# A decoder layer on eight cores: undivided exponentials mixed on four column groups, with the reciprocals spread by a small matmul

**Profiler page.** The page is one execution under the profiler, slowest core; times in us unless marked ns, Lnnn a source line. Parts: engine busy times, 40 slices in busy tenths (PEclk is TensorE's granted clock), DMA queues, the critical chain, the costliest instruction groups (busy, mean ns, idle before and its releaser), DMA issues.

```text
span 97.6 us, 1469 instructions; the slowest of 8 cores (93.9 to 97.6 us)
## 1 busy us (share of the span) xinstructions
PE 81.1 (83%) x532; PEld 64.5 (66%) x532; DVE 53.7 (55%) x136; ACT 44.9 (46%) x116; POOL 37.3 (38%) x42
## 2 busy tenths in 40 slices
PE   6777979998839668638999999999998999998900
PEld 4466969765538456427678887897985888796500
DVE  0044736699969995999334043033055348869450
ACT  5253321498996299505053818375516012651040
POOL 5200002079019904990000770569998000460000
PEclk9999999999999999996699999999999999999996
DMA  2999999999999993000000000000000000000002
GB/s 33 302 251 276 311 326 282 336 346 349 348 336 361 329 321 110 5 0 0 0 0 0 0 0 0 7 0 0 0 0 0 0 0 7 0 0 0 0 0 54
DMA packets 2774, 11.44 MB, mean 117 GB/s; under 512 B 400, under 2 KB 528, under 8 KB 1872
## 3 DMA queue, kind: packets, MB, share of 16 engines
q1 hardware_dynamic: 2768, 11.36, 36.7%
HBM read 11.23 MB, written 0.13 MB: 116 GB/s over the span
## 4 chain that ended last, share of the span: by engine, by line
PE 49%; DVE 21%; DMA 12%; ACT 11%; issue 2%; SPq 2%; ACTq 0%; DVEq 0%
PE bank L286 12%; DMA wq_sb<-wq 12%; PE bank L215 5%; DVE probs_sb L642 5%; PE bank L327 4%; PE bank L428 4%; PE bank L407 4%; PE bank L396 4%; PE bank L303 4%; ACT junk_sb L545 3%; DVE fn_sb L716 3%; DVE neg_max_sb L634 2%; DVE wv_hl_sb L677 2%; ACT probs_sb L497 2%; ACT fn_hl_sb L487 2%
## 5 line engine op out<-in xcount | busy, mean ns | idle before, releaser
L215 PE MATMUL bank<-zeros_sb 128*128 128x256 bf16 x106 | 14.2, 292 | 0.9 <-DVE zeros_sb L680 0.9
L286 PE MATMUL bank<-fn_hl_sb,xwk_hl_sb 128*128 128x512 f32 x48 | 14.2, 438 | 0.8 <-issue 0.8
L215 PEld LDWEIGHTS bank<-zeros_sb 128*128 128x128 bf16 x106 | 10.9, 105 | 3.2 <-DVE zeros_sb L680 0.9
L286 PEld LDWEIGHTS bank<-fn_hl_sb,xwk_hl_sb 128*128 128x128 f32 x48 | 9.2, 202 | 3.1 <-issue 1.2
L819 POOL TENSOR_TENSOR wv_hl_sb<-wv_sb,wv_hl_sb 128x512 fp32r<-128x512 f32 x4 | 5.7, 1444 | 13.7 <-ACT wv_hl_sb L487 13.7
L864 POOL TENSOR_TENSOR xk_sq_sb<-xk_sq_sb 128x512 f32<-128x512 f32 x3 | 3.8, 1276 | 15.2 <-ACT xk_sq_sb L514 15.2
L642 DVE TENSOR_SCALAR probs_sb<-probs_sb,rden_sb 128x128 f32<-128x128 f32 (+1 forms) x16 | 9.1, 612 | 0.3
L318 PE MATMUL bank<-x_hl_sb,wk_hl_sb 128*128 128x256 f32 x48 | 7.1, 298 | 1.8 <-ACT x_hl_sb L487 1.8
L819 POOL TENSOR_TENSOR xwk_hl_sb<-xwk_sb,xwk_hl_sb 128x512 fp32r<-128x512 f32 x4 | 5.3, 1340 | 8.1 <-ACT xwk_hl_sb L487 8.1
L318 PEld LDWEIGHTS bank<-x_hl_sb,wk_hl_sb 128*128 128x128 f32 x48 | 6.2, 189 | 2.8 <-ACT x_hl_sb L487 2.5
L497 ACT ACTIVATE probs_sb<-bank,neg_max_sb 128x128 f32<-128x128 f32 (+1 forms) x16 | 6.6, 422 | 3.1 <-DVE neg_max_sb L634 3.1
(11 more groups left out here) (147 smaller groups left out, 167.8 us busy)
## 6 DMA issues: line engine op xcount, KB each, us to landing
first_sb<-first SPq DMA_DIRECT2D x4, 384.0 KB, 6.1
rows_sb<-rows SPq DMA_DIRECT2D x1, 1152.0 KB, 24.0
wq_sb<-wq SPq DMA_DIRECT2D x1, 1024.0 KB, 11.3
wv_sb<-wv SPq DMA_DIRECT2D x1, 1024.0 KB, 14.3
fn_sb<-ctx_rows SPq DMA_DIRECT2D x1, 1024.0 KB, 17.1
xwk_sb<-xwk SPq DMA_DIRECT2D x1, 1024.0 KB, 19.3
wo_sb<-wo SPq DMA_DIRECT2D x1, 1024.0 KB, 21.8
xwq_sb<-xwq SPq DMA_DIRECT2D x1, 1024.0 KB, 26.4
```

Source lines behind the costliest of these rows:

```text
L215: pe.matmul(dst[:, 0:2 * P], zeros[:].to_broadcast([P, P]), zeros[:].to_broadcast([P, 2 * P]), start=True, stop=True)
L286: ins = pe.matmul(x_bank[f % 2][:], w_hl["xwk"][:, s, k, f * P:(f + 1) * P], fn_hl[:, m, k], start=(i == 0), stop=(i == len(steps) - 1))
```

**Starting point.**

| | before |
|---|---|
| time, two runs | 99.05 and 105.97 us (median 102.51) |
| profiled execution | 99.72 us |
| its span on the slowest core (core 3) | 97.6 us |
| spans of the eight cores | 93.9 to 97.6 us |
| busy: TensorE / VectorE / ScalarE / GpSimd | 81.1 / 53.7 / 44.9 / 37.3 us |
| shares of the chain that ended last | PE 49%, DVE 21%, DMA 12%, ACT 11% |

**Reference program.**

```python
# x (2, 256, 512), ctx (2, 512, 512); 32 heads of 16
q = (x @ Wq.T + bq)  # and k, v likewise, split into heads
scores = einsum('bhqd,bhkd->bhqk', q, k) / sqrt(16)        # causal mask
att = softmax(scores, axis=-1)
out = einsum('bhqk,bhkd->bhqd', att, v)
x = layernorm(x + out @ Wo.T + bo)
x = layernorm(x + cross_attention(x, ctx))   # RMS-normed context, Q and K
x = layernorm(x + ffn(x))                    # quantized, gate/up/down
```

**Patch.** The exponentials are no longer divided: they are transposed and multiplied with v as they come from ScalarE. Per chunk, VectorE puts the reciprocals of the row sums into a matrix (`shares`: row = (query, head), column = query), and two small matmuls against a 0/1 matrix of the constants spread them over the features and queries of the chunk. The mixed values are multiplied with them where bv was added before; bv now goes onto v itself, for which it is loaded as rows. The product with v is cut in twelve matmuls per chunk, on four column groups of 32 features (two heads) each, which read only the columns of their two heads, for six matmuls on two groups. Both value copies are on VectorE. Some tiles share storage with k_t.

```diff
             def turn_probs(n):
-                pe.wait_ge(done["probs"], n + 1)
+                pe.wait_ge(done["exp"], n + 1)
...
-            def mix(n):
-                c, q = n // PER_CHUNK, n % PER_CHUNK
-                if q == 0 and c:
-                    pe.wait_ge(done["attn"], c)
-                pe.wait_ge(done[("turned_even", "turned_odd")[n % 2]], n // 2 + 1)
-                f = slice(n * QROWS, (n + 1) * QROWS)
-                sums = pv_bank[q * QROWS:(q + 1) * QROWS, 0:2 * P].rearrange("p (h n) -> p h n", h=2)
-                pt = probs_t[:, n % 2]
-                pe.matmul(sums[:, 0], v[:, 0, f], pt[:, 0:LOW], start=True, stop=True)
-                pe.matmul(sums[:, 1], v[:, 0, f], pt[:, LOW:LOW + P], start=True, stop=False)
-                ins = pe.matmul(sums[:, 1], v[:, 1, f], pt[:, LOW + P:LOW + HIGH], start=False, stop=True)
+            def mix(c):
+                if c:
+                    pe.wait_ge(done["attn"], c)
+                pe.wait_ge(done["shares"], c + 1)
+                for q in range(PER_CHUNK):
+                    pe.matmul(pv_bank[q * QROWS:(q + 1) * QROWS, P:P + TQ], of_head, shares[:, c % 2, q].rearrange("p h i -> p (h i)"),
+                              start=True, stop=True)
+                pe.wait_ge(done["turned_even"], c + 1)
+                pe.wait_ge(done["turned_odd"], c + 1)
+                pairs = [(q, a, slice((2 * q + a) * 2 * HD, (2 * q + a + 1) * 2 * HD)) for a in range(2) for q in range(PER_CHUNK)]
+                def part(t, h, place, start, stop):
+                    for q, a, r in pairs:
+                        f = slice(c * P + r.start, c * P + r.stop)
+                        pt = probs_t[:, (c * PER_CHUNK + q) % 2, place].rearrange("p (i e) -> p i e", e=QH)[:, :, 2 * a:2 * a + 2]
+                        ins = pe.matmul(pv_bank[r, h * TQ:(h + 1) * TQ].rearrange("p (i e) -> p i e", e=2), v[:, t, f], pt,
+                                        start=start, stop=stop)
+                    return ins
+                part(0, 0, slice(0, LOW), True, True)
+                part(0, 1, slice(LOW, LOW + P), True, False)
+                part(1, 1, slice(LOW + P, LOW + HIGH), False, True).then_inc(done["mixed"], 1)
...
 # TensorE's order: mix(c) stands where the second quad of the chunk was mixed (chunk 2: after cross_keys(0, 1, 2))
...
 # ScalarE
-            act.wait_ge(done["v_summed"], 2)
-            copy(v[:, 1], v_bank[1][:]).then_inc(done["v_act"], 1)
...
 # VectorE
-            def normalise_probs(n):
-                dve.wait_ge(done["exp"], n + 1)
-                own(dve.reciprocal(rden[:, n], den[:, n]))
-                for half, place in enumerate((slice(0, LOW), slice(LOW, LOW + HIGH))):
-                    p = probs[:, n % 4, place]
-                    ins = dve.tensor_scalar(p, p, rden[:, n, half:half + 1], None, ALU.mult)
-                ins.then_inc(done["probs"], 1)
+            def shares_of(c):
+                n = slice(c * PER_CHUNK, (c + 1) * PER_CHUNK)
+                dve.wait_ge(done["exp"], n.stop)
+                own(dve.reciprocal(rden[:, n], den[:, n]))
+                if c >= 2:
+                    dve.wait_ge(done["mixed"], c - 1)
+                dve.tensor_tensor(shares[:, c % 2].rearrange("p q h i -> p (q h) i"),
+                                  of_query.unsqueeze(1).to_broadcast([P, PER_CHUNK * KT, HALF]),
+                                  flat(rden[:, n]).unsqueeze(2).to_broadcast([P, PER_CHUNK * KT, HALF]), ALU.mult)\
+                   .then_inc(done["shares"], 1)
...
             def select_heads(c):
-                own(dve.tensor_tensor(own_sums[:], pv_bank[:, 0:2 * P].rearrange("p (t e) -> p t e", e=QH),
-                                      sel.unsqueeze(1).to_broadcast([P, TQ, QH]), ALU.mult))
+                own(dve.tensor_tensor(own_sums[:], pv_bank[:, 0:2 * TQ].rearrange("p (t e) -> p t e", e=2),
+                                      own_head.unsqueeze(1).to_broadcast([P, TQ, 2]), ALU.mult))
                 own(dve.tensor_reduce(attn_raw[:], own_sums[:], AX, ALU.add))
-                dve.tensor_scalar(attn[:, c], twice(attn_raw[:]), cols[:, BV + c:BV + c + 1], None, ALU.add).then_inc(done["attn"], 1)
+                dve.tensor_tensor(attn[:, c], twice(attn_raw[:]), twice(pv_bank[:, P:P + TQ]), ALU.mult).then_inc(done["attn"], 1)
+            def values(t):
+                dve.wait_ge(done["v_summed"], t + 1)
+                dve.tensor_tensor(v[:, t], v_bank[t][:], bv_rows, ALU.add).then_inc(done["v"], 1)
...
-            normalise_probs(0)
-            normalise_probs(1)
-            normalise_probs(2)
-            dve.wait_ge(done["v_summed"], 1)
-            dve.tensor_copy(v[:, 0], v_bank[0][:]).then_inc(done["v_dve"], 1)
+            shares_of(0)
+            shares_of(1)
+            dve.wait_ge(loaded["x_bo"], 16)
+            values(0)
+            values(1)
...
-            normalise_probs(3)
             score_max(4)
             score_max(5)
             select_heads(0)
             context_low(0)
             context_low(1)
             score_max(6)
-            normalise_probs(4)
+            score_max(7)
+            shares_of(2)
             context_low(2)
             select_heads(1)
-            normalise_probs(5)
-            score_max(7)
             context_low(3)
-            normalise_probs(6)
-            normalise_probs(7)
+            shares_of(3)
             select_heads(2)
             select_heads(3)
```

More of the change, by code:

```diff
@@ L48 @@
 START_BUSY, SOFTMAX_BUSY, QUANT_BUSY, INNER_BUSY = 17, 16, (38, 8, 3), 24
-COLUMNS = 8
-BQ, BK, BV, XBK, XBQ, QNW, KNW, FNW = (KC * i for i in range(COLUMNS))
+COLUMNS = 7
+BQ, BK, XBK, XBQ, QNW, KNW, FNW = (KC * i for i in range(COLUMNS))
 def decoder_core(nc, a, out):
@@ L76, in decoder_core @@
         cols = sb("cols", [COLUMNS * KC])
-        consts = sb("consts", [P + QH])
+        consts = sb("consts", [P + QH + 2 + HALF + QROWS])
         mask_b, ident, ident_b, ones_d = sb("mask_b", [P], BF16), sb("ident", [P]), sb("ident_b", [P], BF16), sb("ones_d", [P])
         spread_b = sb("spread_b", [HALF, QH], BF16)
-        sel = consts[:, P:P + QH]
+        sel, own_head = consts[:, P:P + QH], consts[:, P + QH:P + QH + 2]
+        of_query = consts[:, P + QH + 2:P + QH + 2 + HALF]
+        of_head = consts[:, P + QH + 2 + HALF:P + QH + 2 + HALF + QROWS]
         sel_scaled = sb("sel_scaled", [QH])
@@ L86, in decoder_core @@
         probs, probs_t = sb("probs", [4, LOW + HIGH]), sb("probs_t", [2, LOW + HIGH])
-        own_sums, attn_raw, attn = sb("own_sums", [TQ, QH]), sb("attn_raw", [TQ]), sb("attn", [KC, 2, TQ])
+        own_sums, attn_raw, attn = sb("own_sums", [TQ, 2]), sb("attn_raw", [TQ]), sb("attn", [KC, 2, TQ])
         neg_max, den, rden = (sb(n, [QUADS, 2]) for n in ("neg_max", "den", "rden"))
+        shares = sb("shares", [2, PER_CHUNK, KT, HALF])
         junk = sb("junk", [D], BF16)
@@ L106, in decoder_core @@
         x_rows_hl, ident_r = sb("x_rows_hl", [2, D], F32R), sb("ident_r", [P], F32R)
-        x_bo, x3b = sb("x_bo", [2, D]), sb("x3b", [D], BF16)
-        x_rows, bo_rows = x_bo[:, 0], x_bo[:, 1]
+        x_bo, x3b = sb("x_bo", [3, D]), sb("x3b", [D], BF16)
+        x_rows, bo_rows, bv_rows = (x_bo[:, i] for i in range(3))
         x2_t = sb("x2_t", [KC, TQ])
-        xq_w, xq_sq = (sb(n, [KC, 2, TQ]) for n in ("xq_w", "xq_sq"))
+        xq_w, xq_sq = sb("xq_w", [KC, 2, TQ]), k_t[:, 2:4].rearrange("p c l -> p (c l)").rearrange("p (k w t) -> p k w t", k=KC, w=2)
         prob_t = sb("prob_t", [ST, 2, TQ])
         quant, quant_t = sb("quant", [D], BF16), sb("quant_t", [KC, 2, TQ], F32R)
-        gated = sb("gated", [I], parts=TQ)
+        gated = k_t[0:TQ, 0]
         inter, qi, qi_t = sb("inter", [I], BF16, TQ), sb("qi", [I], BF16, TQ), sb("qi_t", [IC, TQ], F32R)
@@ L150, in decoder_core @@
         done = sems("zeros eps sel mask x_hi x_lo wk_hi wk_lo wv_hi wv_lo_dve wv_lo_pool xwk_hi xwk_lo "
-                    "k_summed k_act k_dve q_summed q v_summed v_dve v_act scored max exp probs turned turned_even turned_odd mixed attn "
+                    "k_summed k_act k_dve q_summed q v_summed v scored max exp shares turned turned_even turned_odd mixed attn "
                     "rms fn fn_w fn_turned fn_hi fn_lo xk_summed xk xk_sq xk_ss kappa_summed kappa qkw x_bo x_bo_hi x_bo_lo "
@@ L240, in turn_probs @@
                 ins.then_inc(done["turned"], 1)
-            def mix(n):
-                c, q = n // PER_CHUNK, n % PER_CHUNK
-                if q == 0 and c:
+            def mix(c):
+                if c:
                     pe.wait_ge(done["attn"], c)
-                pe.wait_ge(done[("turned_even", "turned_odd")[n % 2]], n // 2 + 1)
-                f = slice(n * QROWS, (n + 1) * QROWS)
-                sums = pv_bank[q * QROWS:(q + 1) * QROWS, 0:2 * P].rearrange("p (h n) -> p h n", h=2)
-                pt = probs_t[:, n % 2]
-                pe.matmul(sums[:, 0], v[:, 0, f], pt[:, 0:LOW], start=True, stop=True)
```

(43 more changed lines are left out.)

**Outcome.**

| | before | after |
|---|---|---|
| all runs | 99.03 to 105.97 us, median 100.66 (10) | 93.37 to 98.27 us, median 94.16 (11) |
| profiled execution | 99.72 us | 93.58 us |
| its span on the slowest core | 97.6 us (core 3) | 91.4 us (core 7) |
| spans of the eight cores | 93.9 to 97.6 us | 89.7 to 91.4 us |
| VectorE busy / TensorE busy | 53.7 / 81.1 us | 46.7 / 78.8 us |

The account below looks back on a forecast made before the run. It took the kernel as bound by a relay of short steps between VectorE, ScalarE and TensorE. 2.3 + 2.2 + 0.85 - 0.6 = 4.75 us, plus about 0.7, 5.4 in all, takes 99.4 to 94.0 us; range 91.0 to 98.3.

Parts of the forecast that it names:

- the division on VectorE's relay: Eight divisions of the exponentials (L642) leave VectorE; two of them stand on the chain at 2.40 and 2.41 us.
- First division: It holds up the next chunk's score maxima, and behind them ScalarE's queue with the context copies; all about 2.3 us earlier.
- TensorE's gap before the second division: From 39.5 to 44.2 us TensorE is busy for 2.51 of 4.70 us; filling that gap gives about 2.2 us.
- The clock: Behind that gap the granted clock is 0.63; full clock would save some 1.7 us, of which half is counted.
- The mixing: Two spreading and twelve mixing matmuls per chunk for six: 0.2 us more on average, about three chunks on chain, 0.6 us.
- the shorter head sums: Halved head sums on VectorE, counted with chunk 2 no longer stalled within about 0.7 us gained.
- the rest: Remainder of the relay, from shorter head sums and chunk 2 no longer stalled: about 0.7 us gained.
- The feared case: 14 small matmuls don't overlap: 2 us more per chunk on TensorE, 8 us against 5 gained, 102 us; slower: 0.05.

**Why the prediction came out right, and which step of it missed.**

It forecast 94.0 us (91.0 to 98.3), faster with 0.84; measured were 94.16 us in the median and 0.942 of the time of before. The main cause was seen rightly, but the closeness of the number is partly luck: of the terms one had the wrong sign, one was cut by an effect that wasn't seen, and on the slowest core the misses nearly cancel.

In what follows the first stretch runs from the start of VectorE's scaling of the context to the first cross keys, the second from there to the output projection; an undisturbed core is one without a half-clock spell there and without a stretched bias step.

**The main cause, the division on VectorE's relay: right, and shown from both sides.** The prediction said that two divisions of 2.4 us each stand on the chain and that the score maxima, ScalarE's queue and TensorE come earlier without them. With only the division left out of the kernel before, the two stretches together fell from 22.73 to 19.28 us on undisturbed cores, and the time to 0.976 (0.960 to 0.991). With the division put back into the changed kernel the time was 99.57 to 101.40 us, that of the kernel before, so the gain is gone with it. In one wording it went too far: from 27.8 to 44.2 us TensorE doesn't wait throughout, it is busy for 12.82 of the 16.40 us on the slowest core of before and waits in gaps between.

**First division, 2.3 us: right in itself, less in the changed kernel.** Left out alone, it shortened the first stretch from 11.72 to 9.47 us, 2.25 us. In the changed kernel the stretch is 10.00 us, 1.72 us less than before, and 0.56 us of these are the packed mixing's (below); on the slowest core (11.12 us) only 0.60 us arrived. The prediction overlooked that ScalarE, rid of the value copy, frees GpSimd's weight splitting earlier (0.57 us behind the start of the scaling, for 1.05), and that VectorE's scaling beside it takes 3.70 us instead of 2.69. With GpSimd held back the scaling took 1.67 us and the stretch 8.11 us.

GpSimd is also behind the price of the division, as far as the trace tells (no run held GpSimd back in the kernel before). Two divisions, of the same two shapes, took 2.40 us where GpSimd worked beside them and 0.55 us where it stood idle until 37.82 us; the kernel before, core 3:

```profile
28.86 4.00 POOL L819 TENSOR_TENSOR xwk_hl_sb<-xwk_sb,xwk_hl_sb 128x512 fp32r<-128x512 f32 x3 [4.41 <-ACT xwk_hl_sb L487]
37.15 0.55 DVE L642 TENSOR_SCALAR probs_sb<-probs_sb,rden_sb 128x128 f32<-128x128 f32 x2
37.82 1.28 POOL L819 TENSOR_TENSOR xwk_hl_sb<-xwk_sb,xwk_hl_sb 128x512 fp32r<-128x512 f32 x1 [3.68 <-ACT xwk_hl_sb L487]
```

The Trainium skill, in "SBUF — State Buffer", section "Who interferes with whom", says that VectorE's `tensor_scalar` can use a pair of ports that it shares with GpSimd, and that the one that issues first keeps the pair for its whole instruction while the other is blocked, not slowed. The traces agree: scalings took either 0.48 us or 1.5 us, one of four the long time in the kernel before, two in the changed kernel and none with GpSimd held back, and GpSimd's instructions beside them took 1.4 us each.

**TensorE's gap before the second division, 2.2 us: right where the bias step was stretched, as it was on the core that the prediction read.** In the second stretch the division's removal alone gave 2.3 us against cores where the bias step ahead of the division took 1.4 us instead of 0.3 (12.11 to 9.81), and 1.2 us against the least disturbed core (11.01 to 9.81).

**The clock, half of 1.7 us: nearly twice what came.** The slowest core of before lost 1.6 us to the low clock (13.69 us in the second stretch, against 12.11 on cores at full clock). In the changed kernel no core had a low clock from 38 to 50 us. But two of eight, the slowest among them, had one around 31 us, where the context's transposes took 1.97 us for 1.09, and lost 1.12 us. So 0.5 us is left of the 0.85 that was counted. That the waits ahead of a low spell bring it about is not shown: with TensorE's waits filled in the kernel before, the granted clock of the second stretch was 1.00 on all cores, but seven of the eight had had a spell earlier, and the time (1.011, 0.994 to 1.028) showed no gain.

**The mixing, 0.6 us dearer: this is the step that failed.** "With four column groups I expect 0.2 us more on average" per chunk; measured were 0.75 us with the spreading matmuls for 1.08 us, 0.33 us less. With the mixing alone put back on two groups, the two stretches grew by 0.56 and 0.87 us, together 1.43 us. Three mixings stand on the chain, as the prediction had it, and their lengths account for all of this (1.12 us for 0.55 in the first stretch, twice 0.93 for 0.49 in the second). So the shorter head sums, which it counted within 0.7 us of "the rest", brought nothing that shows. The feared case, 14 small matmuls that don't overlap, is far off: 24 records (twelve matmuls, two records each) took 0.49 us.

The Trainium skill, in "TensorEngine Tiling (Array Packing)", section "Overview", gives a speedup of up to 4 times for a dimension of at most 32 and up to 2 times for one of at most 64; from two groups to four that is up to 2 times. Here twice as many records of half the columns ran in 0.49 us on four groups for 0.93 us on two, 1.9 times: the trace agrees.

**The balance on the slowest core:** predicted 5.4 us, measured 5.8 us (0.942 of 99.4). In the first stretch 0.60 us came where 2.3 was counted: the division's 2.25 and the packing's 0.56, less 1.01 for the scaling and 1.12 for the clock, which makes 0.68. In the second 5.16 us came (13.69 to 8.53) where the gap and the clock were to give 3.05: 2.3 for the division and the bias step, 1.6 for the clock and 0.87 for the packing make 4.8. That the two deviations offset each other is luck.

On undisturbed cores the balance is 4.23 us (22.73 to 18.50): 3.45 us for the division, 1.43 us for the packing if the two simply add, and the remaining -0.65 us for the rest of the change, which includes VectorE's 1.01 us longer scaling. The other 1.5 us on the slowest core are TensorE's clock and VectorE's stop at the bias step; how often they strike differs from core to core and run to run.

**What to carry to other kernels.**

A short step on an engine that relays between others costs its full length once per turn; scaling the product instead of the factor takes it out of the relay even if more instructions result. Before pricing a VectorE step, look at what GpSimd does beside it, and after any change that lets GpSimd start earlier, look again: the same scaling took 0.48 or 1.5 us here. Look at single instructions, not at the mean of a group. A step that is dear only beside GpSimd may also be had cheaply by moving GpSimd's work; for the division that wasn't tried. Small matmuls whose outputs lie in different column groups are to be priced by what they take together (24 records in 0.49 us), not one by one.

**What the runs showed of the hardware.**

- Four VectorE scalings of 128x512 float32 in SBUF took 1.67 us alone, 2.69 and 3.70 us beside GpSimd's float32 subtractions: each took 0.48 us, or 1.5 us when a GpSimd instruction was under way. The subtractions took 1.25 us each without the scalings beside them (3.74 us for three) and 1.42 us with them (4.26 us).
- The reductions and products that read PSUM were not stretched by GpSimd: four score maxima took 1.14 us beside a working GpSimd and 1.15 us beside an idle one.
- A half-clock spell at 28 to 34 us cost nothing in the kernel before (first stretch 11.71 us with or without it). With the division left out, a spell at about the same place cost 1.55 us, in the changed kernel 1.12 us: which spell matters changed with the kernel's limit.
